# A run-in reordered: maxima of the first head by key halves, Holt inputs loaded later, their states made inside the maxima

## The chip, the cores and the metric

The kernel runs on the eight cores of one Trainium2 chip, one program on each, with no exchange between them. Each core has TensorE (PE, matrix products into PSUM), VectorE (DVE), ScalarE (ACT), GpSimd (POOL) and SyncE (SP), which issues transfers. The metric is the device time of the slowest core, in microseconds.

## The reference, cut to what matters

The input is x of 4 x 2048 x 256. Its first half of features goes through two branches of 8-head attention, then a feed-forward layer, then a mixture of experts. The second branch gets the features smoothed by Holt's recurrence. Only this concerns the change:

```python
q = (xin @ wq.T + bq).reshape(b, s, H, DK)      # H = 8 heads, DK = 16
k = (xin @ wk.T + bk).reshape(b, s, H, DK)
v = (xin @ wv.T + bv).reshape(b, s, H, DK)
scores = einsum('bshd,bthd->bhst', q, k) / sqrt(DK)
a = softmax(scores)
o = einsum('bhst,bthd->bshd', a, v)
...
nl = ALPHA * xt + (1 - ALPHA) * (level + trend)  # Holt, over 2048 steps
nt = BETA * (nl - level) + (1 - BETA) * trend
...
x2 = layernorm(xsh + mha(xsh, ...))              # xsh: the levels of the first 128 features
```

## The kernel before

Each core takes half of one sequence: 1024 queries against 2048 keys. Attention is cut in 32 units (2 branches x 2 chunks of 512 queries x 8 heads). A unit has 16 score tiles of 128 keys x 512 queries. The maximum over the keys is taken first, from products of its own: `max_scores` makes 16 products of 128 queries x 512 keys for a unit, two of them ("a pair") into one PSUM tile `p_pair`, and VectorE reduces each pair (`take_max`, L613). Of the array's 128 rows a product uses 63: the upper half of the keys (1024) lies in the rows from 64 on, the lower in those from 0 on. So that the scores come out less the maximum, the maxima of a unit are turned to a row (`split_max`, L622; `load_rows` on SP, L259 and L263), and that row is one more row of the queries.

The maxima run 31 products (`LEAD`) ahead of the scores. These 31, before the first score, are the run-in; `attention_plan` writes its order by hand as the list `RUN_IN`, which all engines follow. Before it come the projections: TensorE makes six chunks of keys and queries (`QK_ORDER`: keys 2, 3, queries 0, 1, keys 0, 1; L315), ScalarE takes the high part, VectorE the low one (`parts_ready`), and then the values (`project_v`, L321). The parts are laid out by head with transfers, "stacks": three for each half of the keys (`stack_keys`, L205, on SP) and three for each half of the rows of the queries (`stack_queries`, L221, on POOL). SP's half 1 waits for two chunks, half 0 for all six; POOL waits for four. The first maximum of a head waits for all its twelve.

In the run-in TensorE also makes the smoothed features by Holt's recurrence in block form: products of the inputs with `holt_lout` give states of the blocks (`sum_states`, L425 and L428, into `p_av`), these are joined (`join_states`, L436), and then four groups of levels are made, each in two pieces: from the states (`level_of_states`, L449) and from the inputs (`levels`, L456). The six inputs for it (`holt_loaded`) are `holt_carry`, `holt_first`, `holt_lout` (256 KB), `x_half` (1 MB), `holt_lin` (64 KB) and `holt_state` (256 KB); SP issues them right behind x and the value bias, ahead of all stacks, at L241. `keep_busy` (L441) is a product whose result nobody reads: 13 of them stand between the maxima.

Order of TensorE before: chunks, values, states, pair 0, join, pair 1, then level pieces every four products and a `keep_busy` behind every pair from pair 2 on. The PE follows its list strictly, and a wait of one job holds up all behind it. POOL's order (stacks of one head after another, from L221) and the experts behind attention aren't changed.

Of the kernel before, what the change touches and what calls it, by code (L numbers as in the profile page):

```python
# [13 lines left out]
DH = D // 2  # L14
KC = D // 128
H, DK = 8, 16
T = 128
# [29 lines left out]
STACK = HALVES * len(Q_PART)  # L47
# [3 lines left out]
LEVELS_FIRST, LEVELS_STRIDE = QUAD, 8  # L51
# [19 lines left out]
def half_of(m):  # L71

    return (m + LEAD + 1) % HALVES


def attention_plan():
# [14 lines left out]
    for i in range(NT // V_TILES):  # L91
        dve_at["v", 0, i * V_TILES] = len(dve_at)
        at[6 + 3 * i, 12] = ("v", 1, i * V_TILES)
# [11 lines left out]
    run_in.append(("states",))  # L105
    made = 0
    for m in range(LEAD):
        if m == HALVES:
            run_in.append(("join_states",))
        if m % LEVELS_STRIDE == LEVELS_FIRST and len(act_at) < NCH:  # L110
            act_at["levels", len(act_at)] = len(act_at)
            run_in.append(("level_states", len(act_at) - 1))
        block(m, run_in)
        if m % HALVES and m > LEVELS_FIRST:
            run_in.append(("keep_busy",))
        if made < len(act_at) and ((m + 1 - LEVELS_FIRST) % LEVELS_STRIDE == LEVELS_STRIDE // 2 or m == LEAD - 1):
            run_in.append(("levels", made))
            made += 1
# [14 lines left out]
def attention(nc, a, shared, handed, early):  # L133
# [11 lines left out]
    with ExitStack() as ctx:  # L145
# [39 lines left out]
            sem("qk_made"), sem("hi_made"), sem("parts_ready"), [sem(f"stacked{h}") for h in range(H)])  # L185
        first_queries, later_queries = ([sem(f"{k}_queries{h}") for h in range(H)] for k in ("first", "later"))
# [15 lines left out]
        def stack_keys(queue, h, half):  # L202

            for j, part in enumerate(K_PART):
                queue.dma_start(ks[SIDE * half + j:SIDE * (half + 1):ROW_STEP, h, :].bitcast(F32),  # L205
                                k_part[part][h:DH:H, half * KEYS:(half + 1) * KEYS].bitcast(F32)).then_inc(stacked[h], 16)
# [10 lines left out]
        def stack_queries(queue, h, done):  # L217

            for half in (1, 0):
                for j, part in enumerate(Q_PART):  # L220
                    queue.dma_start(qs[SIDE * half + j:SIDE * (half + 1):ROW_STEP, h, :].bitcast(F32),  # L221
                                    q_part[part][h:DH:H, :].bitcast(F32)).then_inc(done, 16)

        def wait_stacked(engine, h, branches):

            engine.wait_ge(stacked[h], 16 * STACK * branches)
            engine.wait_ge(first_queries[h], 16 * STACK)
            if branches == 2:
                engine.wait_ge(later_queries[h], 16 * STACK)
# [3 lines left out]
        def _(sp):  # L233
# [4 lines left out]
            for dst, src in ((carry[:, :], a["holt_carry"]), (first[:, :], a["x0_rows"]), (lout[:, :, :], a["holt_out"]),  # L238
                             (hx[:, :, :], a["x_half"].rearrange("(c t) f -> t c f", t=T)),
                             (lin[:, :], a["holt_in"]), (lstate[:, :, :], a["holt_state"])):  # L240
                sp.dma_start(dst, src).then_inc(holt_loaded, 16)  # L241
            sp.dma_start(sel[:, :], a["quad_sum"]).then_inc(sel_loaded, 16)
# [23 lines left out]
            for h in range(3):  # L266
                first_keys(h)
# [26 lines left out]
        def _(pe):  # L294
# [13 lines left out]

            def project_qk(bank, branch, i):
# [16 lines left out]
            def max_scores(m):  # L326

                branch, c, h = unit_of(m // MAX_JOBS)
                j = m % MAX_JOBS
                half, t, kc = half_of(m), j // 2 % TC, j // 2 // TC  # L330
# [108 lines left out]
            def keep_busy():  # L439

                nc.tensor.matmul(p_av[:, 2 * DH:3 * DH], xT[:, 0:T], xT[:, 0:DH], start=True, stop=True)  # L441

            def level_of_states(i):

                bank = act_bank(("levels", i))
                if i == 0:

                    pe.wait_ge(states_set, 1)
# [11 lines left out]
            def levels_to_tokens(i):  # L460
# [6 lines left out]
                for t in range(TC):  # L467
# [5 lines left out]
                    "o_feat": outputs_to_features, "project": project_out, "v": project_v, "y_turn": turn_first, "level_states": level_of_states, "levels": levels, "turn": levels_to_tokens, "states": sum_states, "join_states": join_states,  # L473
                    "keep_busy": keep_busy,
# [5 lines left out]
            for i in range(WARM_UPS):  # L480
                nc.tensor.matmul(p_av[:, :], prob[0][:, 0, 0:T], prob[0][:, 0, :], start=True, stop=True)
# [119 lines left out]
        def _(dve):  # L601
# [5 lines left out]
            def take_max(m):  # L607
                if m % 2 == 0:
                    return
                n, j = m // MAX_JOBS, m % MAX_JOBS  # L610
                t, kc = j // 2 % TC, j // 2 // TC
                pair = full(("max", m // 2))[:, :, :].rearrange("p a c -> p (a c)")
                nc.vector.reduce_max(mpart[n % 2][:, t, kc:kc + 1], pair, AX.X).then_inc(dve_read, 1)  # L613
# [81 lines left out]
            def take_first():  # L695

                banks = full(("y_turn",))
                for i in range(2):

                    wait_stacked(dve, H - 1, BRANCHES)  # L700
# [22 lines left out]
            for t0 in range(0, NT, V_TILES):  # L723
                take_v(0, t0)
# [13 lines left out]
        def _(pool):  # L738
# [4 lines left out]
            def split(i):  # L743
# [4 lines left out]
                if i == 0:  # L748

                    for h in range(H):  # L750
                        wait_stacked(pool, h, 1)
# [29 lines left out]
            for h in range(H):  # L781
# [3 lines left out]
                stack_queries(pool, h, first_queries[h])  # L785
# [24 lines left out]
            for k, (_, dst, at) in enumerate(ff_pieces):  # L810

                pool.wait_ge(act_full, ACT_AT["score", step_of(OCH * H - H + k, NT - 1)] + 1)
                stack_queries(pool, k, later_queries[k])
# [979 lines left out]
```

## Time and profile before

| | us |
|---|---|
| median of the runs | 662.98 |
| profiled execution, as timed | 666.08 |
| its span on core 0, the slowest | 664.3 |
| its shortest span, core 5 | 650.2 |

In the profile, PE is busy for 610.4 us of core 0's span, DVE for 493.1, ACT for 384.2. A row of the timeline gives start, length, engine, line, operation, what it writes and reads, and how many instructions were merged; in brackets stands idle time of the engine ahead of it and what ended that. A fp32 product counts as two records. A row of the view by stretches gives the stretch, its length, then PE, PE's weight loads, DVE, ACT and POOL busy with their counts, the TensorE clock that was granted (1.00 is 2.4 GHz, 0.50 is 1.2 GHz), the mean share of the 16 DMA engines and GB/s.

### The profile page before, as it was taken

The page shows a single profiled execution, that of the slowest core. Times are in us where ns is not written, and L with a number is a line of the kernel's source. Part 1 is how long each engine was busy: PE and PEld are TensorE (multiplying, and loading weights), DVE is VectorE, ACT ScalarE, POOL GpSimd, SP SyncE. Part 2 cuts the span into 40 slices and gives each one's busy share as a digit, 9 for nine tenths or more (in the row PEclk, how much of TensorE's full clock was granted, in tenths as well). Part 3 has the DMA queues.
Part 4 walks back from the last instruction along what each step waited for, and adds up shares of the span by engine and source line. Part 5 has one row for each costly group of instructions (what it writes and reads, how often), then busy time and mean ns, then how long its engine had stood idle before and what let it go on. Part 6 is the DMA issues. An engine that isn't in the chain of part 4 may idle for free. (4 is left out here: it accounts for less than half of the span.)

```text
span 664.3 us, 10051 instructions; the slowest of 8 cores (650.2 to 664.3 us)
## 1 busy us (share of the span) xinstructions
PE 610.4 (92%) x3634; PEld 335.4 (50%) x3634; DVE 493.1 (74%) x665; ACT 384.2 (58%) x727; POOL 168.5 (25%) x208
## 2 busy tenths in 40 slices
PE   8997999999989999999999998899897898999994
PEld 4452333333323333333333332488776786888883
DVE  5568888877888988988978885368876869554444
ACT  3017887777777877878868878577531242222221
POOL 4994101121394430000000001222003523333220
PEclk9689999999999999999999999999897999999998
DMA  7545110000243321100000000291013122334321
GB/s 200 149 126 129 41 35 0 1 2 1 48 130 98 109 64 42 26 1 0 1 2 1 1 1 1 70 325 66 1 14 99 42 56 54 59 65 94 64 34 33
DMA packets 39753, 38.01 MB, mean 57 GB/s; under 512 B 24198, under 2 KB 28312, under 8 KB 39672
## 3 DMA queue, kind: packets, MB, share of 16 engines
q1 hardware_dynamic: 35544, 28.17, 18.2%
q0 software_dynamic: 4016, 9.19, 4.8%
q8 instruction: 30, 0.49, 0.3%
q14 instruction: 19, 0.16, 0.1%
q10 hardware_dynamic: 144, 0.00, 0.0%
HBM read 23.51 MB, written 1.11 MB: 37 GB/s over the span
## 5 line engine op out<-in xcount | busy, mean ns | idle before, releaser
L613 DVE TENSOR_REDUCE max_part<-p_pair 128x1 f32<-128x1024 f32 x256 | 305.4, 1221 | 57.9 <-PE p_pair L339 56.5
L590 ACT ACTIVATE prob<-p_score 128x512 f32<-128x512 f32 x512 | 270.8, 603 | 77.3 <-PE p_score L356 77.3
L339 PE MATMUL p_pair<-k_rows,q_rows 63*128 63x512 f32 x512 | 198.2, 467 | 18.4 <-ACT prob L590 5.2
L356 PE MATMUL p_score<-q_rows,k_rows 64*128 64x512 f32 x512 | 199.8, 464 | 2.8 <-ACT prob L590 2.8
L339 PEld LDWEIGHTS p_pair<-k_rows,q_rows 63*128 63x128 f32 x512 | 83.3, 187 | 192.1 <-ACT prob L590 143.1
L373 PE MATMUL p_av<-prob,v_ones 128*32 128x512 f32 x1024 | 136.4, 604 | 2.4 <-ACT prob L590 0.7
L356 PEld LDWEIGHTS p_score<-q_rows,k_rows 64*128 64x128 f32 x512 | 82.5, 184 | 12.8 <-ACT prob L590 12.5
L1387 DVE TENSOR_TENSOR act_lo<-gated,act_hi 128x512 fp32r<-128x512 f32 x52 | 48.3, 928 | 47.8 <-ACT act_hi L1276 47.6
L1291 ACT ACTIVATE gated<-p_unit 128x512 f32<-128x512 f32 x36 | 21.6, 599 | 106.2 <-PE p_unit L1086 83.8
L1668 POOL TENSOR_TENSOR gated<-gated,cw_all 128x512 f32<-128x512 f32 x32 | 43.9, 1376 | 112.6 <-ACT gated L1291 70.3
L1084 PE MATMUL p_unit<-h_feat,w_experts_high 128*128 128x512 f32 x144 | 58.2, 404 | 7.0 <-DVE gated L1379 7.0
L1085 PE MATMUL p_unit<-h_feat,w_experts_high 128*128 128x512 f32 x144 | 57.8, 401 | 0.0
L1086 PE MATMUL p_unit<-h_feat,w_experts_low 128*128 128x512 f32 x144 | 57.8, 401 | 0.0
L221 POOL DMA_DIRECT2D q_rows<-y_feat x96 | 46.0, 486 | 32.4 <-PE p_score L356 21.3
L1084 PE MATMUL p_acc<-w_experts_high,act_hi 128*128 128x256 f32 x144 | 41.5, 288 | 5.2 <-DVE act_lo L1387 5.1
L1276 ACT ACTIVATE act_hi<-gated 128x512 fp32r<-128x512 f32 x52 | 32.7, 628 | 22.9 <-DVE gated L1379 15.0
L830 POOL TENSOR_TENSOR z_scale<-z_var_eps,z_power 128x8 f32<-128x8 f32 x1 | 1.7, 1667 | 159.6 <-DVE z_var_eps L682 159.6
L1086 PE MATMUL p_acc<-w_experts_high,act_lo 128*128 128x256 f32 x144 | 40.6, 282 | 0.0
L1085 PE MATMUL p_acc<-w_experts_low,act_hi 128*128 128x256 f32 x144 | 40.5, 281 | 0.0
L373 PEld LDWEIGHTS p_av<-prob,v_ones 128*32 128x32 f32 x1024 | 20.8, 108 | 35.6 <-issue 19.5
L1379 DVE TENSOR_TENSOR gated<-p_unit,gated 128x512 f32<-128x512 f32 x36 | 24.6, 682 | 16.9 <-POOL gated L1668 16.8
L1084 PEld LDWEIGHTS p_unit<-h_feat,w_experts_high 128*128 128x128 f32 x144 | 27.6, 192 | 12.6 <-DVE gated L1379 7.7
(193 smaller groups left out, 704.2 us busy)
## 6 DMA issues: line engine op xcount, KB each, us to landing
cw_all<-cw_kept SPq DMA_DIRECT2D x32, 256.0 KB, 4.8
w_raw<-in_experts SPq DMA_DIRECT2D x17, 384.0 KB, 13.2
k_rows<-k_part SPq DMA_DIRECT2D x96, 64.0 KB, 2.1
q_rows<-y_feat POOLq DMA_DIRECT2D x96, 64.0 KB, 2.6
q_rows<-max_neg SPq DMA_DIRECT2D x128, 0.5 KB, 2.0
ff_raw<-in_ff POOLq DMA_DIRECT2D x8, 256.0 KB, 4.1
x_feat<-in_x_feat SPq DMA_DIRECT2D x4, 256.0 KB, 5.7
x_in<-in_x_own SPq DMA_DIRECT2D x2, 512.0 KB, 7.2
```

Source lines behind the costliest of these rows:

```text
L221: queue.dma_start(qs[SIDE * half + j:SIDE * (half + 1):ROW_STEP, h, :].bitcast(F32), q_part[part][h:DH:H, :].bitcast(F32)).then_inc(done, 16)
L339: done = nc.tensor.matmul(banks[:, side, :], qs[row:row + MAX_ROW, h, q0:q0 + T], ks[row:row + MAX_ROW, h, kc * C:(kc + 1) * C], start=Tru ...
L356: nc.tensor.matmul(bank[:, :], ks[row:row + SIDE, h, key:key + T], qs[row:row + SIDE, h, c * C:(c + 1) * C], start=True, stop=True).then_i ...
L373: last = nc.tensor.matmul(p_av[32 * j:32 * j + 2 * DK, :], va[branch][:, col:col + 2 * DK], prob[quad % 2][:, j, :], start=(quad == 0), st ...
L590: nc.scalar.activation(prob[k // QUAD % 2][:, k % QUAD, :], bank[:, :], ACT.Exp, scale=1.0 / DK ** 0.5).then_inc(act_read, 1)
L613: nc.vector.reduce_max(mpart[n % 2][:, t, kc:kc + 1], pair, AX.X).then_inc(dve_read, 1)
L1084: nc.tensor.matmul(dst, lhs[0], rhs[0], start=start, stop=False)
L1085: nc.tensor.matmul(dst, lhs[0], rhs[1], start=False, stop=False)
L1086: return nc.tensor.matmul(dst, lhs[1], rhs[0], start=False, stop=stop)
L1276: nc.scalar.activation(act_hi[side][:, :], gated[side][:, :], ACT.Copy).then_inc(high_made, 1)
L1387: nc.vector.tensor_tensor(act_lo[side][:, :], gated[side][:, :], act_hi[side][:, :].bitcast(F32), ALU.subtract).then_inc(operand, 1)
L1668: nc.gpsimd.tensor_tensor(gated[side][:, :], gated[side][:, :], cwb[:, n % CW_BUFS, :], ALU.mult).then_inc(weighted, 1)
```

## The change

The run-in's list is written anew. Values are now jobs of the list (they stay first). The first unit takes its maxima by halves: its first four pairs go over the upper keys, the next four over the lower ones, and both products of a pair have the same half (`max_of`); the semaphores of stacks are split by half, so the first pair waits for the upper ones alone. Behind pairs 0 to 3 and behind pair 14 stands a `keep_busy` (five in place of 13, the same shape, by the helper `idle`); behind pair 4 the states, behind pair 5 the join, behind pairs 6 to 13 one piece of levels each, states piece and input piece in turn. SP issues head 0's six key stacks ahead of the six Holt inputs and the small `quad_sum`, and the stacks of heads 1 and 2 behind them.

```diff
-STACK = HALVES * len(Q_PART)
+STACK = len(Q_PART)
-LEVELS_FIRST, LEVELS_STRIDE = QUAD, 8
+STATES_AFTER = 4
+IDLE = T
...
-def half_of(m):
-
-    return (m + LEAD + 1) % HALVES
+def max_of(m):
+
+    j = m % MAX_JOBS
+    if m < MAX_JOBS:
+        half = 1 - j // HALF_TILES
+        return half, j % HALF_TILES // 2, j % 2, half
+    return (m + LEAD + 1) % HALVES, j // 2 % TC, j // 2 // TC, j // 2 // TC
...
-    run_in.append(("states",))
-    made = 0
+    for i in range(NT // V_TILES):
+        values(i)
+    pieces = 0
     for m in range(LEAD):
-        if m == HALVES:
+        block(m, run_in)
+        pair = m // HALVES
+        if m % HALVES == 0:
+            continue
+        if pair == STATES_AFTER:
+            run_in.append(("states",))
+        elif pair == STATES_AFTER + 1:
             run_in.append(("join_states",))
-        if m % LEVELS_STRIDE == LEVELS_FIRST and len(act_at) < NCH:
-            act_at["levels", len(act_at)] = len(act_at)
-            run_in.append(("level_states", len(act_at) - 1))
-        block(m, run_in)
-        if m % HALVES and m > LEVELS_FIRST:
+        elif pair < STATES_AFTER or pieces == 2 * NCH:
             run_in.append(("keep_busy",))
-        if made < len(act_at) and ((m + 1 - LEVELS_FIRST) % LEVELS_STRIDE == LEVELS_STRIDE // 2 or m == LEAD - 1):
-            run_in.append(("levels", made))
-            made += 1
+        else:
+            i = pieces // 2
+            if pieces % 2 == 0:
+                act_at["levels", i] = len(act_at)
+            run_in.append(("levels" if pieces % 2 else "level_states", i))
+            pieces += 1
...
+            first_keys(0)
             for dst, src in ((carry[:, :], a["holt_carry"]), (first[:, :], a["x0_rows"]), (lout[:, :, :], a["holt_out"]),
                              (hx[:, :, :], a["x_half"].rearrange("(c t) f -> t c f", t=T)),
                              (lin[:, :], a["holt_in"]), (lstate[:, :, :], a["holt_state"])):
                 sp.dma_start(dst, src).then_inc(holt_loaded, 16)
             sp.dma_start(sel[:, :], a["quad_sum"]).then_inc(sel_loaded, 16)
...
-            for h in range(3):
+            for h in range(1, 3):
                 first_keys(h)
...
-                if j == 0 and c == 0:
-
-                    wait_stacked(pe, h, branch + 1)
+                if m < MAX_JOBS:
+                    if m % HALF_TILES == 0:
+
+                        wait_stacked(pe, h, 1, half)
+                elif m % MAX_JOBS == 0 and c == 0:
+
+                    for i in range(HALVES):
+                        wait_stacked(pe, h, branch + 1, i)
...
             def keep_busy():
 
-                nc.tensor.matmul(p_av[:, 2 * DH:3 * DH], xT[:, 0:T], xT[:, 0:DH], start=True, stop=True)
+                idle(p_av, xT, IDLE)
...
-            for t0 in range(0, NT, V_TILES):
-                project_v(0, t0)
-
-            pe.wait_ge(parts_ready, QK_CHUNKS)
             for job in RUN_IN:
```

## Rows read from the trace of the kernel before

**Rows 1.** Cores view: span of a core and its mean granted clock.

```profile
core 0: 664.3 us, clock 0.976
...
core 3: 656.5 us, clock 0.982
```

**Rows 2.** Stretches of core 0; the clock is the third number from the end.

```profile
17.40:20.80 3.40, 1.74 (x37) 1.13 (x36) 1.29 (x2) 0.28 (x1) 3.11 (x7) 1.00 0.71 211
20.80:37.90 17.10, 17.10 (x49) 9.45 (x48) 9.96 (x9) 0.86 (x2) 15.76 (x27) 0.50 0.39 116
37.90:48.60 10.70, 10.70 (x54) 6.14 (x52) 8.29 (x7) 1.20 (x2) 9.92 (x19) 1.00 0.44 124
```

**Rows 3.** Stretches of core 3, the whole run-in.

```profile
17.00:41.20 24.20, 22.06 (x135) 12.81 (x135) 19.00 (x18) 2.34 (x5) 22.57 (x39) 1.00 0.49 134
```

**Rows 4.** Timeline of PE on core 3: first maximum, first score.

```profile
20.52 0.50 PE L339 MATMUL p_pair<-k_rows,q_rows 63*128 63x512 f32 x2 [1.10 <-DMA k_rows<-k_part]
...
41.17 0.74 PE L356 MATMUL p_score<-q_rows,k_rows 64*128 64x512 f32 x2
```

**Rows 5.** Timeline of PE on core 0, the run-in.

```profile
17.87 0.37 PE L425 MATMUL p_av<-holt_first,holt_carry 2*32 2x128 f32 x2 [0.46 <-DMA holt_state<-in_holt_state]
18.18 1.08 PE L428 MATMUL p_av<-x_half,holt_lout 128*32 128x128 f32 x32
20.45 0.50 PE L339 MATMUL p_pair<-k_rows,q_rows 63*128 63x512 f32 x2 [1.19 <-DMA k_rows<-k_part]
20.88 0.64 PE L436 MATMUL p_av<-state_parts,quad_sum 128*32 128x128 f32 x2
...
22.17 2.07 PE L449 MATMUL p_score<-holt_state,holt_states 32*128 32x512 f32 x2
24.17 0.79 PE L339 MATMUL p_pair<-k_rows,q_rows 63*128 63x512 f32 x2
24.89 0.79 PE L441 MATMUL p_av<-x_feat 128*128 128x128 f32 x2
...
26.93 1.92 PE L456 MATMUL p_score<-holt_lin,x_half 128*128 128x128 f32 x8
...
36.42 1.76 PE L456 MATMUL p_score<-holt_lin,x_half 128*128 128x128 f32 x8
38.11 0.50 PE L339 MATMUL p_pair<-k_rows,q_rows 63*128 63x512 f32 x2
38.54 0.49 PE L441 MATMUL p_av<-x_feat 128*128 128x128 f32 x2
38.96 0.50 PE L339 MATMUL p_pair<-k_rows,q_rows 63*128 63x512 f32 x2
...
48.57 0.73 PE L356 MATMUL p_score<-q_rows,k_rows 64*128 64x512 f32 x2
```

**Rows 6.** Timeline of POOL on core 0: query stacks of head 0.

```profile
14.04 3.10 POOL L221 DMA_DIRECT2D q_rows<-y_feat  x6 [8.87 <-DVE y_feat L661]
```

**Rows 7.** Transfers issued from 14 to 15.3 us: count, KB, us to landing.

```profile
q_rows<-y_feat POOLq DMA_DIRECT2D x3, 64.0 KB, 2.7
```

**Rows 8.** Timeline of PE on core 0 in the score loop.

```profile
71.89 0.50 PE L339 MATMUL p_pair<-k_rows,q_rows 63*128 63x512 f32 x1
...
72.23 0.78 PE L339 MATMUL p_pair<-k_rows,q_rows 63*128 63x512 f32 x2
```

**Rows 9.** Timeline of SP on core 0: issues of transfers.

```profile
3.60 0.34 SPq L241 DMA_DIRECT2D holt_carry<-in_holt_carry  x1
...
6.35 5.38 SPq L241 DMA_DIRECT2D holt_lin<-in_holt_in  x1
...
16.54 1.24 SPq L205 DMA_DIRECT2D k_rows<-k_part  x2
```

**Rows 10.** DMA queues (packets, MB, share of engines), 10 to 12, then 18.4 to 27.

```profile
q1 hardware_dynamic: 310, 0.59, 96.8%
...
q0 software_dynamic: 405, 0.81, 32.0%
```

More of the change, by code:

```diff
@@ L184, in attention @@
         qk_made, hi_made, parts_ready, stacked = (
-            sem("qk_made"), sem("hi_made"), sem("parts_ready"), [sem(f"stacked{h}") for h in range(H)])
-        first_queries, later_queries = ([sem(f"{k}_queries{h}") for h in range(H)] for k in ("first", "later"))
+            sem("qk_made"), sem("hi_made"), sem("parts_ready"), [[sem(f"stacked{i}_{h}") for h in range(H)] for i in range(HALVES)])
+        first_queries, later_queries = (
+            [[sem(f"{k}_queries{i}_{h}") for h in range(H)] for i in range(HALVES)] for k in ("first", "later"))
         states_summed, parts_taken, states_joined, states_set = (
@@ L205, in stack_keys @@
                 queue.dma_start(ks[SIDE * half + j:SIDE * (half + 1):ROW_STEP, h, :].bitcast(F32),
-                                k_part[part][h:DH:H, half * KEYS:(half + 1) * KEYS].bitcast(F32)).then_inc(stacked[h], 16)
+                                k_part[part][h:DH:H, half * KEYS:(half + 1) * KEYS].bitcast(F32)).then_inc(stacked[half][h], 16)
         def turn_weights(branch):
@@ L221, in stack_queries, with wait_stacked @@
                     queue.dma_start(qs[SIDE * half + j:SIDE * (half + 1):ROW_STEP, h, :].bitcast(F32),
[L222 to L227, printed above, removed]
+                                    q_part[part][h:DH:H, :].bitcast(F32)).then_inc(done[half][h], 16)
+        def wait_stacked(engine, h, branches, half):
+            engine.wait_ge(stacked[half][h], 16 * STACK * branches)
+            engine.wait_ge(first_queries[half][h], 16 * STACK)
             if branches == 2:
-                engine.wait_ge(later_queries[h], 16 * STACK)
+                engine.wait_ge(later_queries[half][h], 16 * STACK)
         @block.sync
@@ L237, in _ @@
             sp.dma_start(bv[:, :, :], a["bias_v"]).then_inc(bv_loaded, 16)
[L238 to L242, printed above, removed]
             def first_keys(h):
@@ L307, in dve_banks, with idle @@
                 return p_dve[n % PAIRS]
+            def idle(bank, src, columns):
+                nc.tensor.matmul(bank[:, 0:columns], src[:, 0:T], src[:, 0:columns], start=True, stop=True)
             def project_qk(bank, branch, i):
@@ L480, in _ @@
             for i in range(WARM_UPS):
-                nc.tensor.matmul(p_av[:, :], prob[0][:, 0, 0:T], prob[0][:, 0, :], start=True, stop=True)
+                idle(p_av, prob[0][:, 0, :], C)
             pe.wait_ge(w_loaded, 16)
@@ L698, in take_first @@
                 for i in range(2):
-                    wait_stacked(dve, H - 1, BRANCHES)
+                    for half in range(HALVES):
+                        wait_stacked(dve, H - 1, BRANCHES, half)
                     nc.vector.tensor_copy(yT[0][:, i, :], banks[:, i, :]).then_inc(norm_step, 1)
@@ L750, in split @@
                     for h in range(H):
-                        wait_stacked(pool, h, 1)
+                        for half in range(HALVES):
+                            wait_stacked(pool, h, 1, half)
                 pool.wait_ge(act_read, ACT_AT["qk", 1, i] + 1)
```

28 lines of the change are left out of this document (16 added, 12 removed).

## The prediction

> **What bounds the kernel now.** I read the cores first, then the clock in stretches, then TensorE's order of work in the run-in, then who issues which transfer. The time is that of the slowest core, and core 0 has the longest span, 664.3 us, against 656.5 for core 3 [rows 1]. Most of that difference is made before the first score. On core 0 TensorE has the full clock (2.4 GHz) up to 20.8 us, then 0.50 of it (1.2 GHz) for 17.1 us, and the full clock again after that [rows 2]. Core 3 has 1.00 throughout the same work [rows 3]. From the first maximum to the first score core 3 takes 41.17 - 20.52 = 20.65 us [rows 4], core 0 48.57 - 20.45 = 28.1 us [rows 5]. Three cores (0, 1 and 6) have this half-clock stretch of 17 us in the profiled execution. So the run-in is bound by TensorE, at whichever clock it has: it is busy for all 17.10 us of that stretch, and VectorE for 9.96 [rows 2]. From its first score to its end core 0 needs 664.3 - 48.6 = 615.7 us, which the change doesn't touch.
>
> What the engine did before the clock fell: the values end at 17.41 (17.87 less the 0.46 idle), the wait for the Holt inputs follows, then the state products from 17.87 to 19.26, then 1.19 us of waiting for the stacked keys, and the first maximum at 20.45 [rows 5]. That is 3.0 us with 1.74 busy in 3.4 [rows 2], most of it the small state products. Before the clock rose it had run pairs, keep_busy and level products without a gap, last the levels from 36.42 on [rows 5].
>
> **The change, part by part.** *First maximum.* Before, it needs all six key stacks of head 0, half of which wait for the last of six chunks; after, only the upper keys and the upper queries. The six query stacks are issued from 14.04 in 3.10 us, so the third at about 15.2 [rows 6]; such a stack lands 2.7 us later [rows 7], at 17.9. The key stacks of that half wait for two chunks, the queries for four, so the queries are last. TensorE is done with the values at 17.41. First maximum at 17.9 in place of 20.45: 2.5 us sooner.
>
> *Maxima by key halves.* In the first unit both products of a pair now use the same rows of the array. Before, they use different ones and start together (two at 38.11 take 0.50 together) [rows 5]. In the score loop a new product starts on each half of the array every 0.34 us (71.89 to 72.23) [rows 8]; that is my price for the second product of a pair. Eight pairs: 8 x 0.34 = 2.7 us more TensorE at the full clock. With 0.43 from a pair to keep_busy and 0.42 from that to the next pair (38.11, 38.54, 38.96) [rows 5], one of the first four pairs takes 0.34 + 0.43 + 0.42 = 1.19 us. TensorE gets to the states at 17.9 + 4 x 1.19 + 0.77 = 23.4 us.
>
> *keep_busy.* Thirteen become five (four early, one at the end): 8 x 0.42 = 3.4 us less TensorE work at the full clock. Nothing is hidden by that; what it covered is the clock.
>
> *Holt inputs.* SP now issues them behind head 0's six key stacks. The last of these starts at 16.54 and takes about half of 1.24 us, so the Holt transfers start at 17.2; from the first of them to the small one behind x_half SP needs 2.75 us (3.60 to 6.35) [rows 9]. By the tiles' shapes they are 0.26 + 1.05 + 0.07 + 0.26 = 1.64 MB. The first large one would be issued at about 18.5; with 1 us to the first byte (an estimate) they flow from 19.4. Alone, at the 295 GB/s that SP's queue moved with 96.8% of the engines (0.59 MB from 10 to 12 us) [rows 10], they take 5.6 us and are there at 25.0: the lower end. But POOL's query stacks for heads 1 and 2 run just then, with 32% of the engines' time from 18.4 to 27 us [rows 10]. With 68% of 295 it is 200 GB/s, 8.2 us, 27.6 us. With another us to the last completion (an estimate), 28.6 is the upper end. I take 27.3, near the shared rate. The Trainium skill's DMA: Bandwidth & Descriptors (Issuing engines are not separate DMA queues) says that transfers issued by different engines run on the same 16 DMA engines and interleave; by it the sum is this one, and if the queues were apart it would be 2.3 us less. The traces before agree that both queues have shares at once, and no row shows Holt beside the stacks.
>
> So a wait takes the place of the one that goes: at the full clock TensorE stands from 23.4 to 27.3, 3.9 us, at the states. Everything in TensorE's order is behind it: the maxima of pairs 5 to 14, so VectorE, and the level products, so ScalarE. Moved behind Holt on SP's queue are the stacks of heads 1 and 2; head 1 is wanted at pair 8. The small transfer behind x_half holds SP for 5.38 us, since the queue is full (6.35) [rows 9]; as long again and SP is through with Holt near 26, issues head 1's six stacks at 0.62 each, and the last lands near 32. With the wait, pair 8 comes at 33 at the full clock and at 38 at half, so this is hidden; without the wait it would cost about 2.5 us. The rows of maxima follow pair 7 and have the level products of pairs 8 to 13 to land behind.
>
> *At nothing:* two semaphores in place of one for stacks and queries, the column of a partial maximum, the helper for idle products (same shapes). They add waits that have long been met, and the number of maxima, reductions and transfers is the same. Values were already ahead of the maxima on both engines.
>
> **The forecast: half clock from the wait to the scores.** Before, 3.0 us of waiting and small products were followed by half clock on core 0. Now there are 3.9 us of nothing, then the same state products, then pairs without keep_busy. I expect the clock to fall on all cores or nearly all. And before, it came back only after a level group amid keep_busy; now five keep_busy are left, and none between pairs 4 and 13. So I expect it to stay low until the scores. Prices at half clock [rows 5]: pair to the next item 0.72 (24.17 to 24.89), the second product of a serial pair 0.68 (twice 0.34, an estimate), level states 2.00 (22.17 to 24.17), levels 1.92, joining 0.64, states between 1.39 and twice that, 2.1. From 27.3: states 2.1; pair 5 and join 1.40 + 0.64; pair 6 and level states 3.4; pair 7 and levels 3.3; pairs 8 to 13, three with level states (2.72) and three with levels (2.64), 16.1; pair 14 and keep_busy 1.45; the rest to the score 0.4. Sum 28.8, first score at 56.1 against 48.57: +7.5 us. Busy lengths overlap a little, so I take +7. With core 0's 615.7 behind it the profiled execution, 666.08 us, would be 673. It stands 3.1 us over the median of the runs, 662.98; the same +7 gives **670 us**. Its own range is 667 to 673: Holt between 25.0 and 28.6 is -2.3 to +1.3, the states' price -0.7 to +0.7, and +1 for first score steps at half clock.
>
> **Rivals.** *The full clock holds (faster).* For it: five of eight cores had the clock through most of the run-in, core 3 among them after a wait of 1.10 us like core 0's [rows 4], and serial pairs keep TensorE busy from 17.9 on. Then the work is core 3's 20.65 + 2.7 - 3.4 + 1.39 (states, now inside) = 21.3 us; with the wait of 3.9 the first score is at 17.9 + 21.3 + 3.9 = 43.1, 5.5 us sooner than core 0's: 657.5. Were Holt in time, 39.2 and 653.6, less what then waits for head 1's stacks. It decides if Holt lands within about 1 us of 23.4, or if the clock holds over the wait all the same. Against it: the bytes above can't land before 25.0.
>
> *The clock comes back midway (no change).* The clock falls, but a level group brings it back. By the half-clock prices levels end at 38.1, 43.5 and 48.9; the rest at the full clock (a pair 0.43, a level product 1.0, half its length at half clock) is 10, 7 and 4 us. First score 48.1, 50.5 or 53 against 48.57: about 662.5 to 667.5, middle 664.5. The Trainium skill's TensorE: Matmul & The Clock Gate (Why this matters for your kernels) says that TensorE kept continuously busy gets its full clock; by that rule the clock returns early and this rival holds. The trace agrees only in part: core 0 was busy for all 17.10 us at 0.50 before it returned [rows 2]. For it also: the clock did return on core 0 with a level group, and groups now come closer together. Against it: the slowest core counts, so all eight would have to be back in time.
>
> **Chances and range.** Forecast 0.50, clock back midway 0.25, full clock 0.25. 670 is the likeliest case's number. From 656.5 to 673 leaves out the best of the full-clock cases (about 0.08) and the worst of the forecast (about 0.07). A measurement of this kernel tells a difference of about 2% from none, 649.7 or 676.2. Faster by more needs the full clock and Holt in time and more: 0.03. Slower by more needs half clock well into the scores: 0.05. Within: 0.92.
>
> **What would show it.** Right: the first maximum near 17.9; a wait of TensorE for a Holt transfer ahead of the state products, ending near 27; PEclk 0.50 from then, or sooner, to the first score on nearly every core; first score near 56. Wrong on Holt: no such wait, or under 1 us. Wrong on the clock: PEclk 1.00 from 27 us on, first score near 43. Wrong on pairs: the first four at 0.85 us, not 1.19. A stretch after the first score that differs from 615.7 us by over 3 us on core 0 would say that the change acts where I didn't look.

## The result, and the profile after

The changed kernel takes 677.94 us in the median (676.96 to 685.39), the one before 667.15 beside it: a ratio of 1.0217, with a 95% interval of 1.0157 to 1.0277. So it is slower, by 1.6 to 2.8%; whether by more than 2% is open. Ratios here and below compare fast runs with fast runs, and so are not those of the medians given: the 667.15 has a slow run of 682.64 us in it, and without that one the median before is 662.98. The profiled execution took 678.27 us, against 666.08 before.

The cores view of the changed kernel, its shortest and its longest span. No core has a span as short as the longest of before [rows 1], so this is not one unlucky core.

```profile
core 1: 667.0 us, clock 0.964
...
core 7: 676.4 us, clock 0.948
```

Core 7 in stretches: from the first maximum to the fall of the clock, the wait, from the states to the first score, and on to the return of the clock (columns as for [rows 2]).

```profile
18.20:22.30 4.10, 3.92 (x14) 2.07 (x14) 4.10 (x5) 0.00 (x0) 3.81 (x8) 1.00 0.62 152
...
24.40:33.40 9.00, 0.00 (x0) 0.00 (x0) 1.23 (x1) 0.00 (x0) 8.48 (x14) 0.50 1.02 243
33.40:62.30 28.90, 28.88 (x101) 15.36 (x101) 12.40 (x11) 2.94 (x6) 23.02 (x37) 0.50 0.46 135
62.30:70.10 7.80, 7.56 (x31) 3.01 (x29) 5.58 (x6) 4.78 (x10) 0.77 (x2) 0.50 0.33 97
```

Two things are to be seen. TensorE stands for 9.0 us, and the rest up to the first score, 28.9 us, goes at 0.50. But the clock is at 1.00 only up to 22.3 us: it fell two microseconds before TensorE began to wait, after a stretch in which it was busy for 3.92 of 4.10 us. The timeline of PE on core 7 has the same as [rows 5] has for before:

```profile
18.24 0.70 PE L363 MATMUL p_pair<-k_rows,q_rows 63*128 63x512 f32 x2
18.87 0.49 PE L327 MATMUL p_av<-x_feat 128*128 128x128 f32 x2
19.50 0.73 PE L363 MATMUL p_pair<-k_rows,q_rows 63*128 63x512 f32 x2
...
20.63 0.73 PE L363 MATMUL p_pair<-k_rows,q_rows 63*128 63x512 f32 x2
...
23.18 1.22 PE L363 MATMUL p_pair<-k_rows,q_rows 63*128 63x512 f32 x2
33.42 0.63 PE L449 MATMUL p_av<-holt_first,holt_carry 2*32 2x128 f32 x2 [9.03 <-DMA holt_state<-in_holt_state]
33.99 1.94 PE L452 MATMUL p_av<-x_half,holt_lout 128*32 128x128 f32 x32
...
62.27 0.96 PE L380 MATMUL p_score<-q_rows,k_rows 64*128 64x512 f32 x2
```

The first score is at 62.27, and 676.4 - 62.27 = 614.1 us follow, about as many as before (615.7). All of the loss is in the run-in. The other cores are alike: the clock fell on all eight between 19.3 and 23.2 us, on six of them ahead of the wait, on cores 1 and 3 by 0.2 and 0.8 us into it; the states began at 27.6 to 33.4; the first score came at 56.5 to 62.3.

SP on core 7 issues the Holt inputs from 17.85 us on; as before [rows 9], the small transfer behind x_half holds it for 4 us:

```profile
17.85 0.55 SPq L280 DMA_DIRECT2D holt_carry<-in_holt_carry  x1
...
20.18 4.09 SPq L280 DMA_DIRECT2D holt_lin<-in_holt_in  x1
24.32 0.64 SPq L280 DMA_DIRECT2D holt_state<-in_holt_state  x1
```

### The profile page after: what moved, and what is told of

It is laid out like the page before. It is cut to its first block and busy times, and to the rows that moved or that the text cites. A ratio compares the mean times of both kernels' runs of the same rounds, so it can differ in the third digit from the quotient of the medians.

```text
span 676.4 us, 10054 instructions; the slowest of 8 cores (667.0 to 676.4 us)
## 1 busy us (share of the span) xinstructions
PE 622.0 (92%) x3618; PEld 341.0 (50%) x3618; DVE 496.2 (73%) x665; ACT 384.1 (57%) x727; POOL 169.3 (25%) x208
## 5 line engine op out<-in xcount | busy, mean ns | idle before, releaser
L363 PE MATMUL p_pair<-k_rows,q_rows 63*128 63x512 f32 x512 | 204.1, 475 | 13.1 <-ACT prob L611 5.5
L380 PE MATMUL p_score<-q_rows,k_rows 64*128 64x512 f32 x512 | 202.1, 469 | 2.8 <-ACT prob L611 2.8
L363 PEld LDWEIGHTS p_pair<-k_rows,q_rows 63*128 63x128 f32 x512 | 85.9, 191 | 190.9 <-ACT prob L611 139.6
L380 PEld LDWEIGHTS p_score<-q_rows,k_rows 64*128 64x128 f32 x512 | 83.9, 186 | 12.8 <-ACT prob L611 12.5
L1408 DVE TENSOR_TENSOR act_lo<-gated,act_hi 128x512 fp32r<-128x512 f32 x52 | 51.4, 988 | 48.9 <-ACT act_hi L1297 48.6
L1400 DVE TENSOR_TENSOR gated<-p_unit,gated 128x512 f32<-128x512 f32 x36 | 24.5, 681 | 11.9 <-POOL gated L1689 11.8
```

Source lines behind the costliest of these rows:

```text
L363: done = nc.tensor.matmul(banks[:, side, :], qs[row:row + MAX_ROW, h, q0:q0 + T], ks[row:row + MAX_ROW, h, kc * C:(kc + 1) * C], start=Tru ...
L380: nc.tensor.matmul(bank[:, :], ks[row:row + SIDE, h, key:key + T], qs[row:row + SIDE, h, c * C:(c + 1) * C], start=True, stop=True).then_i ...
L1408: nc.vector.tensor_tensor(act_lo[side][:, :], gated[side][:, :], act_hi[side][:, :].bitcast(F32), ALU.subtract).then_inc(operand, 1)
```

## The experiments

Each result is a ratio to the kernel before, timed beside it on the same chip. "First score" and "fell" are read on all eight cores of the profiled execution, one of each kernel; a core fell where its clock went to 0.50 between the values and its first score. The kernel before has first scores at 40.4 to 48.9 (median 42.4) and fell on four cores (0, 1, 6, and 7 for 3.4 us); the changed one has 56.5 to 62.3 (median 60.0) and fell on eight.

### Is it the wait? Holt first, with narrow and wide idle products

Theory A was that the first pairs lose the clock by themselves, theory B that the wait does. This kernel takes the wait away by SP's order alone:

```diff
-            first_keys(0)
             for dst, src in ((carry[:, :], a["holt_carry"]), ...
             sp.dma_start(sel[:, :], a["quad_sum"]).then_inc(sel_loaded, 16)
+            first_keys(0)
```

> The changed kernel with one thing undone: SP issues the six Holt inputs ahead of head 0's stacks again, as before the change. So no wait of TensorE at the states. Theory A (the first four pairs, serial on one half of the array with a 128-column keep_busy, already lose the clock): PEclk falls to 0.50 between 19 and 24 us on nearly all cores as in the changed kernel, though nothing waits; states are reached near 25 us, 28.8 us at half clock follow, first score near 54 us, time 4 to 8 us over the kernel before. Theory B (the wait loses it, as the prediction had it): PEclk stays 1.00 on most cores, first score near 40 us, time 6 to 9 us under the kernel before.

Measured: ratio 1.0092 (1.0054 to 1.0129). The states wait on no core, and yet the clock fell on all eight and came back ahead of the first score on one (core 3); first scores 43.5 to 55.8, median 53.0. Core 0 in stretches, values, first pairs and the rest, then the start of its states, with no idle time ahead:

```profile
13.90:17.70 3.80, 3.72 (x33) 3.55 (x32) 2.83 (x5) 0.70 (x2) 3.27 (x7) 1.00 0.56 158
17.70:21.90 4.20, 4.01 (x14) 2.05 (x14) 4.20 (x5) 0.00 (x0) 3.91 (x8) 1.00 0.65 192
21.90:52.60 30.70, 30.70 (x105) 16.33 (x105) 15.16 (x14) 2.93 (x6) 28.60 (x48) 0.50 0.53 145
```

```profile
23.80 0.63 PE L449 MATMUL p_av<-holt_first,holt_carry 2*32 2x128 f32 x2
```

Theory B falls: on cores 0, 2, 5 and 6 the clock goes with no wait over 0.31 us between the values and the states. Some four tenths of the loss (0.92 of 2.17%) are left without the late inputs.

The next kernel changes one line more: the five idle products, behind the first four pairs and behind the last, have 512 columns in place of 128.

```diff
-IDLE = T
+IDLE = C
```

> As the run with Holt first, and the five idle products have 512 columns in place of 128 (about 1.05 us each at the full clock in place of 0.42). Theory A: with denser first pairs the clock stays at 1.00 through the run-in on nearly all cores; the run-in takes 21.3 us of work + 5 x 0.64 = 24.5 us from a first maximum near 18.5, first score near 43 us on every core, time 4 to 7 us under the kernel before. Theory B: the same, as there is no wait in either; then it differs from the run with 128 columns by only the 3 us of idle work, to its loss.

Measured: 1.0136 (1.0054 to 1.0219), so no gain in time, but the clock now holds on six cores. Core 7 lost it at 29.7 us, among the level products, where no idle products stand. Core 2, which holds it, and core 0, which stood for 3.6 us ahead of its first maximum and lost it at 19.0, while it stood (so a wait can do it too):

```profile
17.10:24.50 7.40, 7.40 (x18) 2.62 (x18) 5.30 (x5) 0.00 (x0) 7.05 (x14) 1.00 0.73 196
24.50:41.20 16.70, 16.70 (x102) 8.90 (x101) 13.54 (x12) 2.94 (x6) 15.60 (x26) 1.00 0.40 117
...
16.80:20.40 3.60, 0.02 (x1) 0.00 (x0) 1.29 (x2) 0.00 (x0) 3.31 (x7) 0.81 0.85 210
20.40:63.40 43.00, 42.95 (x116) 19.32 (x116) 18.52 (x16) 2.93 (x6) 34.71 (x56) 0.50 0.42 126
```

A core that holds the clock has its first score at 41.2, one that falls and doesn't recover at 63.9; the spans are 650.0 and 672.0. This is more than one execution's chance: over all those that the ratios compare, a core's mean clock was under 0.98 in 61 of 72 cases with 128 columns, in 5 of 24 with 512, and in 26 of 104 for the kernel before beside them. So the width of the idle products governs the clock in the first pairs; but the time is that of the slowest core, and one fallen core pays for all.

### What the late inputs cost with the clock held

The changed order of SP, with 512 columns behind the first pairs and eight more such products ahead of the states, in the place of the wait:

```diff
-IDLE = T
+IDLE = C
...
         if pair == STATES_AFTER:
+            run_in.extend([("keep_busy",)] * 8)
             run_in.append(("states",))
```

> The changed kernel (Holt behind head 0's stacks) with idle products of 512 columns, and eight more of them ahead of the states, which fill the wait for Holt with 7 to 8 us of products. The wait itself stays: Holt lands at 27 to 33 us, as in the changed kernel. If half clock is what costs (both theories): PEclk 1.00 to the scores, first score 16 us behind Holt's landing, at 44 to 49 us, time 10 to 14 us under the changed kernel and within 5 us of the kernel before. If the late Holt inputs cost by themselves and the clock does not: first score near 60 us as in the changed kernel.

Measured: 1.0133 (1.0084 to 1.0181). The clock held to the scores on seven cores, and these have first scores at 46.3 to 48.8. Core 3, pairs, fill and wait, then states to score:

```profile
15.50:22.00 6.50, 6.50 (x17) 2.37 (x16) 5.40 (x6) 0.00 (x0) 5.92 (x11) 1.00 0.75 195
22.00:30.90 8.90, 8.16 (x20) 3.25 (x18) 1.87 (x2) 0.00 (x0) 8.20 (x15) 1.00 1.05 253
30.90:47.50 16.60, 16.53 (x100) 8.86 (x101) 12.29 (x11) 2.93 (x6) 15.49 (x28) 1.00 0.44 124
```

From the states to the score it is 16.6 us here and 28.9 in the changed kernel: half clock costs 12 us on that stretch. The gain in time is smaller than the 10 to 14 us expected: some 6 us under the changed kernel, as the two ratios differ by 0.84%. Core 0 fell at 35.2 us, behind the states, and has the longest span (667.1). The late inputs cost 6 us more against the held core of the run before (47.5 to 41.2).

### Why the Holt inputs land so late

First POOL's query stacks of heads 1 to 7 are held until the Holt inputs are there, then SP's key stacks of heads 1 and 2 as well:

```diff
+                if h == 1:
+                    pool.wait_ge(holt_loaded, 6 * 16)
                 stack_queries(pool, h, first_queries)
...
+            sp.wait_ge(holt_loaded, 6 * 16)      # second kernel alone
             for h in range(1, 3):
                 first_keys(h)
```

> The changed kernel, but POOL holds the query stacks of heads 1 to 7 until the Holt inputs have landed. If those stacks' share of the DMA engines is what makes Holt late: it lands at 25 to 26 us on all cores in place of 27.6 to 33.4, the first score comes 28.8 us later at half clock, near 54 to 55 us, time 6 to 8 us under the changed kernel. If Holt is slow for itself (all eight cores read it at once, or its rows are slow to fetch): it lands at 27 to 32 us as before, and the time is that of the changed kernel within 2 us.

> The changed kernel, but both POOL's query stacks of heads 1 to 7 and SP's key stacks of heads 1 and 2 wait until the Holt inputs have landed, so that nothing of this core competes with these but head 0's own stacks. If the lateness of the Holt inputs against the forecast (27.6 to 33.4 for 27.3) is that competition: they land at 25.5 to 28.0, 2 us or more sooner than with POOL alone held (26.3 to 30.5), first scores 54 to 57, time 668 to 673. Rival (the lateness is in SP's issues and in the loads themselves, on all eight cores at once): they land as with POOL alone held, 26.3 to 30.5, first scores 55 to 59, time 672 to 676; in either case the clock falls on all eight cores before the states.

Measured: 1.0127 (1.0058 to 1.0196) and 1.0103 (1.0061 to 1.0145); the clock fell on all eight cores in both. The states' rows on the core where they come last in each (core 2, then core 4):

```profile
30.49 0.63 PE L449 MATMUL p_av<-holt_first,holt_carry 2*32 2x128 f32 x2 [5.94 <-DMA holt_state<-in_holt_state]
```

```profile
29.72 0.63 PE L450 MATMUL p_av<-holt_first,holt_carry 2*32 2x128 f32 x2 [5.47 <-DMA holt_state<-in_holt_state]
```

From SP's first Holt issue to the start of the states, as a mean of the eight cores, it is 14.3 us in the changed kernel, 11.9 with POOL's stacks held, and 11.1 with all held. So 3.2 us are the stacks of this core, POOL's for the most part, and 11.1 us are left for the Holt inputs beside head 0's own stacks and the loads of the other cores, which no run takes away. The second kernel landed at 26.1 to 29.7, across the bounds of both theories; its mean gain over the first is 0.7 us, not the 2 that the first theory asked for.

### One part alone: by halves, or the states later

The first of these kernels has the order of before on TensorE and SP, and only the first unit's maxima by halves. The second has Holt first, values first and the states behind the fifth pair, but the maxima of before (the rows of both halves at once, all twelve stacks awaited):

```diff
     pieces = 0
     for m in range(LEAD):
...
+    run_in.append(("states",))       # first kernel: the loop of before
...
-    if m < MAX_JOBS:                 # second kernel: max_of without the halves
-        half = 1 - j // HALF_TILES
-        return half, j % HALF_TILES // 2, j % 2, half
```

> One part of the change alone: the kernel before with its own order of the run-in and of SP (Holt inputs first, states ahead of the first maxima), only the first unit's maxima go by key halves, so that the two products of a pair run one behind the other on the same 64 rows. Theory A2 (what loses the clock in the changed kernel is the form of the first pairs: products one behind the other on half the rows, with a short idle product): the clock falls on seven or eight of the cores between the first maximum and 6 us behind it, where before it fell on three of eight (core 7 aside), and stays at half level for most of the run-in; first score at 53 to 56, time 668 to 673. Rival V (it is the order, values then maxima with no states between): the clock does here what it does in the kernel before, first scores near 41 and 48.5, time 661 to 665, same.

> The changed kernel with the Holt inputs issued first, values first and states behind the fifth pair, but the first unit's maxima in the order of before: the two products of a pair on different rows, at the same time, and all 12 stacks awaited ahead of the first one. Theory A2 (the form of the first pairs): first maximum at 19 to 20.5 as before, the clock holds on at least half of the cores (first score 40 to 41.5 there), time 660 to 666, same as before. Rival V (the order): the clock falls on seven or eight cores as in the run with the Holt inputs first, first score 53 to 56, time 668 to 673.

No interval came of these two, so only the clock is read from them; the profiled executions were 672.92 and 673.57 us. By halves alone the clock fell on five cores (first scores 41.5 to 59.3, median 46.0), with the states later on all eight (41.7 to 55.7, median 48.8). Neither theory is borne out as put: with the states later (and five idle products for thirteen) all eight fell, at 18.7 to 22.0 us and behind 2.2 to 5.4 us of standing, the halves alone fell on one core more than before, and with both (the first experiment) the median is 53.0. Two cores of the first kernel, the same program: core 1 holds, core 3 falls behind two stretches in which TensorE was busy throughout. Then core 5 of the second, which stood between the values and the first maximum where before had the states:

```profile
19.00:41.50 22.50, 22.50 (x104) 12.67 (x100) 17.95 (x17) 2.34 (x5) 21.16 (x38) 1.00 0.49 142
...
17.00:21.60 4.60, 4.60 (x65) 4.11 (x63) 3.68 (x6) 0.51 (x1) 4.14 (x8) 1.00 0.42 129
21.60:24.60 3.00, 3.00 (x13) 1.29 (x10) 2.29 (x3) 0.55 (x2) 3.00 (x7) 1.00 0.65 194
24.60:59.30 34.70, 34.70 (x92) 19.69 (x91) 16.23 (x15) 1.79 (x3) 32.56 (x53) 0.50 0.44 128
```

```profile
17.30:20.10 2.80, 0.00 (x0) 0.00 (x0) 0.42 (x1) 0.00 (x0) 2.54 (x6) 1.00 0.81 224
20.10:54.20 34.10, 33.96 (x118) 18.15 (x119) 18.42 (x16) 2.93 (x6) 31.95 (x52) 0.50 0.49 134
```

So the moved states emptied a stretch, and the pairs by halves are a load under which some cores lose the clock with no empty stretch at all. The changed kernel has no such empty stretch: ahead of its fall, or of the wait at the states, it stood for at most 0.31 us at a time. So for its falls the pairs by halves and their short idle products are left; how much the new order behind them adds is not separated. Core 1 also gives the price of the halves at the full clock: 22.5 us from first maximum to first score, where core 3 of before took 20.65 [rows 4], so some 1.8 us.

### Can the run-in hold the clock on all cores, and is that faster?

From the changed kernel with Holt first: two idle products of 512 columns ahead of the first maximum, 256 columns behind the first four pairs and the last, one more such behind the sixth.

```diff
-IDLE = T
+IDLE = 2 * T
...
+    run_in.extend([("fill", None, C)] * 2)
     pieces = 0
...
-            run_in.append(("join_states",))
+            run_in.extend([("fill", 2, 2 * T), ("join_states",)])
```

> A try for a kernel faster than both: the changed kernel with the Holt inputs first, idle products of 256 columns behind the first four pairs (a pair then takes 1.2 us of TensorE, about the 1.13 of its maximum on VectorE), two idle products of 512 columns between the values and the first maximum, and one of 256 columns behind the sixth pair. Theory A2 in its weak form (busy enough on these rows holds the clock; what fell in the run with 512 columns was core 0 behind a 3.6 us wait and core 7 behind the states): the clock holds on seven or eight cores, first maximum 17.5 to 19.5, first score 39 to 41.5, time 653 to 659, about 1% faster than before. Rival (256 columns are too little on 64 rows, whatever stands ahead): the clock falls on most cores within 6 us of the first maximum, first score 52 to 56, time 667 to 673.

Measured: 0.9983 (0.9915 to 1.0052), the same as before and not the 653 to 659 us expected. Six cores held with first scores at 41.3 to 44.5, two fell (57.7 and 59.8).

The other tries start from the kernel before. The gap ahead of its first maximum is filled, or its idle products are made wider, behind all pairs or behind the first four:

```diff
+    run_in.extend([("fill",)] * 2)                 # a: 512 columns each, ahead of the states
     run_in.append(("states",))
...
-        if m % HALVES and m > LEVELS_FIRST:
+        if m % HALVES:                             # b: 256 columns behind every pair
             run_in.append(("keep_busy", ...))      # c: 256 behind the first four, then 128
```

a alone, b alone, then a and b:

> The kernel before with two idle products of 512 columns (1.06 us each at full clock) between the values and the states, in the stretch 17.4 to 20.8 where TensorE of core 0 was busy for 1.74 of 3.4 us ahead of the fall of its clock. Theory A2 and the reading of before (that stretch is what loses the clock on cores 0, 1 and 6): states at 19.5 to 20, first maximum at 20.5 to 21.3, the clock holds on seven or eight cores, first score 41 to 42, time 653 to 659. Rival (the fall on those cores is set by the pairs behind the first maximum, in which the idle stretch has no part): three or more cores fall again near 21, first score 48 to 50, time 661 to 665.

> The kernel before with an idle product of 256 columns behind every pair of maxima, the first two included, and nothing in the stretch ahead of the first maximum. Theory P (light pairs lose the clock): most of the cores that fell in before hold it now, at most two cores fall, time 655 to 661. Rival W (the wait between the values and the first maximum loses the clock by itself, whatever follows): three or more cores fall at 20 to 22, first score 48 to 50 there, time 661 to 665, same as before.

> A try for a kernel faster than both, from the kernel before: two idle products of 512 columns between values and states, as in the run with the gap filled, and an idle product of 256 columns (0.53 us at full clock) behind every pair of maxima, the first two included, in place of 128 columns behind all but the first two. In the run with the gap filled alone four of eight cores still fell 1.0 to 2.6 us behind the first maximum. Theory P (light pairs lose the clock, a wait ahead of them helps): the clock holds on seven or eight cores, a pair with its idle product takes about 1.0 us of TensorE, less than the 1.13 of its maximum, so first score stays at 41 to 42.5; time 654 to 660. Rival (256 columns are still too light in some cores): three or more cores fall, first score 48 to 50 there, time 660 to 665.

c alone, then a and c:

> A try for a kernel faster than both: the kernel before with an idle product of 256 columns behind each of the first four pairs of maxima (the first two had none) and 128 columns as before behind the rest. In the run with 256 columns behind every pair the clock held on all eight cores, but the first score came 24.6 us behind the first maximum, against 20.65 on core 3 of the kernel before, and the time stayed the same. Here the idle products cost 2 x 0.64 + 2 x 0.21 = 1.7 us in place of 4. If the light first pairs are what loses the clock: it holds on seven or eight cores, first score 22.3 us behind the first maximum (42 to 44), time 0.5 to 1% under the kernel before, 657 to 661. Rival (the idle products behind all later pairs were needed too): three or more cores fall between 22 and 32 us, first score 48 to 51 there, same time as before.

> The kernel before with both edits: two idle products of 512 columns between the values and the states, and idle products of 256 columns behind the first four pairs of maxima, 128 behind the rest. With the first edit alone four cores fell 1.0 to 2.6 us behind the first maximum; with the second alone three cores fell, those whose TensorE had stood for the Holt inputs for 1.1 to 2.5 us. If the two stretches lose the clock each by itself: with both filled it holds on seven or eight cores, first score 42 to 44.5, time 657 to 661, 0.5 to 1% under the kernel before. Rival (these are chance falls that neither edit governs): three or more cores fall between 19 and 26 us, first scores 47 to 51 there, same time as before.

| | ratio (interval) | cores that fell | first scores | mean clock under 0.98 (before beside it) |
|---|---|---|---|---|
| a | 0.9959 (0.9918 to 1.0000) | 5, one of them from 40.3 us | 41.2 to 49.3 | 5 of 64 (15 of 72) |
| b | 0.9995 (0.9945 to 1.0045) | 0 | 43.9 to 46.7 | 9 of 64 (20 of 80) |
| a and b | 0.9982 (0.9939 to 1.0025) | 0 | 44.4 to 47.8 | 7 of 80 (20 of 80) |
| c | 1.0014 (0.9968 to 1.0060) | 3 | 41.1 to 48.9 | 13 of 72 (27 of 104) |
| a and c | 0.9996 (0.9950 to 1.0043) | 0 | 42.1 to 44.8 | 7 of 64 (19 of 64) |

The columns on falls and first scores are of one execution; the last column counts the cores of all executions that the ratio compares, and takes in half clock behind the first score too.

With c alone, the three cores that fell are those whose TensorE had stood for the Holt inputs, for 1.1 to 2.5 us; cores 1 and 5 fell ahead of their first pair. With a and c none fell. Core 1 of c, then core 4 of a and c:

```profile
16.20:18.90 2.70, 0.21 (x3) 0.14 (x2) 1.29 (x2) 0.00 (x0) 2.41 (x5) 1.00 0.93 189
18.90:32.60 13.70, 12.99 (x59) 6.50 (x58) 4.90 (x4) 0.54 (x2) 12.71 (x22) 0.50 0.54 143
```

```profile
17.50:21.80 4.30, 3.06 (x39) 1.36 (x37) 1.29 (x2) 0.28 (x1) 4.01 (x8) 1.00 0.82 210
21.80:44.10 22.30, 22.26 (x103) 12.54 (x103) 17.97 (x16) 2.06 (x4) 20.61 (x35) 1.00 0.41 111
```

An empty stretch alone does not settle it, though. With b alone the clock holds on core 7 behind a stretch with only 1.89 busy of 4.90:

```profile
17.00:21.90 4.90, 1.89 (x41) 1.27 (x39) 1.39 (x3) 0.28 (x1) 4.61 (x9) 1.00 0.84 211
21.90:46.50 24.60, 24.60 (x103) 12.85 (x103) 17.97 (x16) 2.06 (x4) 22.79 (x40) 1.00 0.50 126
```

Nor does one execution. Up to the fifth pair b and c are the same program, yet none fell with b and three with c, at 19.0 to 20.7 us, before the two differ; and three of the five low clocks of a are in its profiled execution.

So the run-in can be held at the full clock on all eight cores, as it was in one execution each of three kernels. In the last column all five kernels are below the one before, the three with the gap ahead of the first maximum filled (a) the most; that the first pairs of this order need wider products as well is not shown. And it buys no time beyond the interval. TensorE is busy throughout at the full clock too, so that each idle column is paid for: 24.6 us from first maximum to first score with b, against 20.65 [rows 4]. No kernel here is shown to be faster than the one before; a alone comes nearest.

## Why the prediction was wrong

The direction and the mechanism of the cost were forecast (half clock from the states to the scores, on all cores); two steps failed all the same: one in size, the landing of the Holt inputs, and one in cause, the fall of the clock.

**The mis-sized term: when the Holt inputs are there.** "I take 27.3", with 28.6 as the upper end. They were there at 27.6 to 33.4, and the slowest core has the last of these. In the profiled execution, on core 7, they make: 6.1 us later than 27.3, 28.85 us of half-clock work (62.27 - 33.42) where 28.8 was said, 1.6 us less behind the score. The forecast's own sum, 56.1 + 615.7 and 1.8 around the span, is 673.6; 6.1 - 1.6 on top is 678.1, and 678.27 was measured. So this term carries the miss there. Between 670 and the median of 677.94 lie 7.9 us, and a second term has a part in them: the step from the profiled execution to the median was put at 3.1 us down, as before, and was 0.3 (678.27 to 677.94), which makes 2.8; the rounding of 7.5 to 7 makes 0.5. What the Holt term got wrong is the loads by themselves: from the first issue to the landing 7.8 us alone was forecast (17.2 to 25.0), and with the stacks of the later heads held it took 11.1. The two single microseconds in its sum, to the first byte and to the last completion, stand in no row. The share of the stacks was about right, 2.3 to 3.6 forecast, 3.2 measured. The Trainium skill's DMA: Bandwidth & Descriptors (Issuing engines are not separate DMA queues) has all engines' transfers on the same 16 DMA engines; by that rule the two queues delay each other, and holding POOL's agrees, with 11.9 for 14.3 us. And the price was one core's, while the slowest core counts: the eight differ by 5.8 us.

**The wrong cause: "Half clock from the wait to the scores."** The fall was put down to 3.9 us of nothing at the states. It came 2.1 us ahead of that wait on core 7, ahead of it on six of eight cores, and with no wait at all on core 0 of the first experiment. In its place stand the first pairs: products by halves with 128 idle columns, in the stretch that the states and level products had filled; 512 columns there turned eight falls into two. A wait can lose the clock as well, so one of 9 us might have, but no run brings a held clock up to such a wait. The signs named had allowed a fall sooner than the wait, with no cause given for one. That half clock stood over the stretch as forecast is luck as far as its cause goes. The sum did not suffer, since the fall comes so little earlier; but whoever had acted on it, by loading Holt sooner, would have kept a kernel 0.9% slower than before.

**Points that held.** A pair with its idle product took 1.26 and 1.13 us (18.24, 19.50, 20.63) for 1.19. Clock low to the first score: on all eight cores. The tail: 614.1 for 615.7. The price of the halves over all eight pairs did not: 2.7 us forecast, some 1.8 measured.

**The first maximum** came at 16.48 on core 0, sooner than the 17.9 forecast, and at 15.6 to 18.2 on the eight. The step left out that the Holt inputs had been competing with x: SP's first key stack, which waits for two chunks, is issued at 12.5 before as a mean of the cores, at 10.2 after, and at 12.2 again with Holt first. It was worth nothing, as TensorE then stood the longer.

**The rivals.** Full clock: its work behind the wait, 43.1 - 27.3 = 15.8 us, is near the 16.6 that the held cores took; what it lacked was the clock. Clock back midway: on no core of the changed kernel, but on core 3 of the first experiment at 29.8 us and on four cores with the states later. The rule named there, from the Trainium skill's TensorE: Matmul & The Clock Gate (Why this matters for your kernels), that a TensorE kept continuously busy gets its full clock, is not what the trace shows here: busy for 28.88 of 28.90 us at 0.50, with no return before 70.1. The measurement decides.

**The range** ended at 673, since it took Holt's bounds from one queue's rate on one core; 5.8 us of spread between cores was not in it, and the 3.1 us of the step to the median were taken off its upper end too.

## What to carry to other kernels

A wait that one sees behind a fall of the clock need not be its cause: look at the granted clock by stretches ahead of the wait, and take the wait away before building on it. Moving light work (here the states and level products) out of a start-up stretch can cost more than the wait it removes, because what fills TensorE there also holds its clock; and filling it with idle products costs their length wherever TensorE sets the pace. Loads that all cores start at the same moment are to be priced on the slowest of them, not at the rate of one queue at its best.

## What the runs showed of the hardware

Busy time alone did not decide the clock. It fell behind 3.92 busy of 4.10 us in the changed kernel, and behind 7.60 of 7.60 on core 3 with halves alone, while core 1 kept it in the same program; which products ran mattered, as 512 in place of 128 idle columns turned eight falls into two. What decides between two cores of one program stays open.

On some cores the Holt loads start slowly. On core 7 of the changed kernel, and on core 2 with POOL's stacks of the later heads held, so that none of those were in the way, little moves for 2 us shortly behind the issue of x_half (the last three numbers are clock, DMA share and GB/s):

```profile
22.00:24.00 2.00, 2.00 (x6) 1.06 (x5) 1.97 (x2) 0.00 (x0) 1.71 (x4) 0.58 0.39 103
```

```profile
20.00:22.00 2.00, 2.00 (x6) 1.29 (x6) 2.00 (x2) 0.00 (x0) 0.00 (x0) 0.64 0.31 40
```

Cores 0 and 3 of the changed kernel have such a stretch as well: in the slowest 2 us between the issue of x_half and the states these three cores moved 18 to 56 GB/s, the other five 138 or more. It is not all of the lateness, as core 4, one of the five, had the longest way from the first issue to the states, 16.75 us. On core 7 the share was 1.02 over the wait that follows, at 243 GB/s, and the query stacks took far longer to land than the 2.7 us before [rows 7]. The view of transfers of core 7, issued from 18 to 34 us (count, KB, median us to landing):

```profile
q_rows<-y_feat POOLq DMA_DIRECT2D x20, 64.0 KB, 6.5
```

Why the loads start so slowly on those cores wasn't tried.
